# Place and moment of the sums of squares, and the moment of the residual loads, in a Mamba-2 mixer with a ternary feed-forward layer

### What does this kernel compute?

```python
proj = hidden_states @ in_proj_w.T                 # 2048 -> gate 4096, hbc 4352, dt 64
gate, hbc, dt = jnp.split(proj, [INTER, INTER + CONV_DIM], axis=-1)
hbc = jax.nn.silu(causal_conv4(hbc) + conv_b)      # -> hs, Bm, Cm
dt = jax.nn.softplus(dt + dt_bias)
# state = state * exp(dt * A) + dt * x * B;  y = C . state + D * hs
y = y * jax.nn.silu(gate)
var = jnp.mean(y * y, axis=-1, keepdims=True)      # over the 4096 channels
y = y * jax.lax.rsqrt(var + EPS) * norm_weight
mixer = y @ out_proj_w.T
x = _layernorm(x + mixer)                          # x here is the residual
x = _layernorm(x + ffn(x))
```

### Which lines change?

The squares of blocks 0 to 30 go into the place of `y_b[31]`, the last block's y, which is not written before block 31; those of block 31 keep the old buffer. That buffer lies on the accumulator of the convolution's second half, so two waits on the sums of squares go. The sum of squares of block b - 2 moves on TensorE from behind "H" 1 to behind "H" 3. SyncE waits, ahead of the eight residual loads, until the fourth block of output weights has landed (`unit_in[3], 3` is the landing of weight block 3, counted from 0).

```diff
-    ysq_t = at(139272, T, BF16)
+    ysq_t = [y_b[31]] * 31 + [at(139272, T, BF16)]
...
             group("H", b, 1)
-            if b >= 2:
-                square_sums(b - 2)
             group("H", b, 2)
             states(b - 1)
             group("H", b, 3)
+            if b >= 2:
+                square_sums(b - 2)
             group("G", b, 0)
...
                     v.wait_ge(silu_s, b, 1)
-                    v.wait_ge(sq_mm, b - 1) if b else None
+                    v.wait_ge(sq_mm, b - 1) if b == 31 else None
...
                     if q >= 2 and b >= 2:
                         s.wait_ge(y_v, b - 2, "y2")
-                        s.wait_ge(sq_mm, b - 2)
...
             s.wait_ge(y_v, b, "y2")
             s.wait_ge(sq_mm, b - 1) if b else None
-            se.square(ysq_t, y_b[b]).then_inc(sq_s.mark(b), 1)
+            se.square(ysq_t[b], y_b[b]).then_inc(sq_s.mark(b), 1)
...
     def ffn_sync(ye, y):
         y.wait_ge(proj_mm, ("G", 31, 1))
+        y.wait_ge(unit_in[3], 3)
         for tt in range(NTT):
             ye.dma_start(out=r_t[tt], in_=x_tok_d[tt * 128:(tt + 1) * 128, :]).then_inc(resid_in[tt].mark(0), 16)
```

More of the change, by code:

```diff
@@ L372, in square_sums @@
             for c in range(8):
-                mm = te.matmul(pb[7][:, c:c + 1], ysq_t[:, c * 128:(c + 1) * 128], ones_c, start=(b == 0 and c == 0),
+                mm = te.matmul(pb[7][:, c:c + 1], ysq_t[b][:, c * 128:(c + 1) * 128], ones_c, start=(b == 0 and c == 0),
                                stop=(b == 31 and c == 7))
```

### What does the profiler show before the change?

How to read it: one execution, slowest core, us unless ns; L and a number is a source line. 1 busy time by engine, 2 the same in 40 slices (tenths; PEclk the granted TensorE clock), 3 DMA queues, 4 the chain that set the end, 5 groups by cost and what they waited for, 6 DMA issues and landing times.

```text
span 2572.4 us, 37636 instructions; the slowest of 8 cores (2561.3 to 2572.4 us)
## 1 busy us (share of the span) xinstructions
PE 2355.1 (92%) x12880; PEld 1143.1 (44%) x12880; DVE 1379.1 (54%) x2002; ACT 1046.2 (41%) x1048; POOL 386.3 (15%) x445
## 2 busy tenths in 40 slices
PE   4699999999999995999359999999998999999998
PEld 1355555455555552444124444444443444444443
DVE  1667677677677672334515667750004776772223
ACT  0466656566655661001443444442222444444220
POOL 1032342242332331000210000000000000000000
PEclk8899999999999997999679999999999999999999
DMA  9345435434435337654136444456765544446633
GB/s 150 64 74 84 102 74 94 92 75 100 86 76 102 82 74 202 99 82 82 82 66 113 84 84 94 85 104 139 150 136 111 90 91 83 89 92 151 139 71 131
DMA packets 62263, 256.06 MB, mean 100 GB/s; under 512 B 7040, under 2 KB 15680, under 8 KB 40448
## 3 DMA queue, kind: packets, MB, share of 16 engines
q0 software_dynamic: 29712, 160.80, 37.6%
q1 hardware_dynamic: 32368, 92.87, 12.2%
HBM read 388.95 MB, written 25.49 MB: 161 GB/s over the span
## 4 chain that ended last, share of the span: by engine, by line
PE 65%; DMA 12%; DVE 9%; ACT 6%; issue 4%; POOL 2%; DVEq 0%; SPq 0%; ACTq 0%; POOLq 0%
PE pb L500 24%; PE pb L555 13%; PE pb L316 7%; DMA space<-a_dram 7%; PE pb L454 6%; PE pw L555 4%; PE pw L500 4%; PE pb L494 2%; DVE space L636 2%; PE pw L454 2%; DMA space<-wip 2%; DMA space<-x_q 2%; POOL space L1299 2%; DVE space L685 2%; DVE space L671 1%
## 5 line engine op out<-in xcount | busy, mean ns | idle before, releaser
L316 PE MATMUL pb<-space 128*128 128x512 bf16 (+1 forms) x3184 | 715.9, 382 | 11.4 <-DMA space<-wip 11.1
L500 PE MATMUL pb<-space 128*128 128x512 f16 x2880 | 633.8, 380 | 12.4 <-ACT space L1193 11.2
L316 PEld LDWEIGHTS pb<-space 128*128 128x128 bf16 x3184 | 306.1, 99 | 368.1 <-issue 28.5
L1172 ACT ACTIVATE space<-space 128x4096 f16<-128x4096 bf16 x96 | 345.6, 3605 | 270.2 <-DMA space<-wd 232.8
L500 PEld LDWEIGHTS pb<-space 128*128 128x128 f16 x2880 | 282.0, 98 | 354.3 <-issue 16.4
L1299 POOL TENSOR_SCALAR space<-space 128x128 f32<-128x128 f32 x256 | 278.9, 1089 | 598.2 <-ACT space L1082 581.7
L555 PE MATMUL pb<-space 128*128 128x512 f16 x1536 | 336.6, 379 | 0.0
L636 DVE SCALAR_TENSOR_TENSOR space<-space 128x1024 f32<-128x1024 bf16 x201 | 257.9, 1283 | 15.2 <-DVE space L636 0.9
L1180 ACT ACTIVATE space<-space 128x512 f16<-128x512 f32 x128 | 80.6, 630 | 430.8 <-DVE space L850 430.8
L555 PEld LDWEIGHTS pb<-space 128*128 128x128 f16 x1536 | 150.3, 98 | 181.2
L454 PE MATMUL pb<-space 128*128 128x512 bf16 x672 | 150.4, 384 | 29.5 <-DMA space<-wop 29.1
(11 more groups left out here) (171 smaller groups left out, 2408.7 us busy)
## 6 DMA issues: line engine op xcount, KB each, us to landing
space<-wgu POOLq DMA_DIRECT2D x64, 1024.0 KB, 8.4
space<-wip POOLq DMA_DIRECT2D x33, 1024.0 KB, 10.6
space<-a_dram SPq DMA_DIRECT2D x64, 512.0 KB, 9.1
space<-wd POOLq DMA_DIRECT2D x32, 1024.0 KB, 8.4
space<-wop POOLq DMA_DIRECT2D x16, 1024.0 KB, 11.1
space<-x_q POOLq DMA_DIRECT2D x4, 2048.0 KB, 49.7
space<-dec_dram SPq DMA_DIRECT2D x32, 256.0 KB, 7.3
space<-x_tok SPq DMA_DIRECT2D x8, 1024.0 KB, 22.0
```

The source lines that it names most:

```text
L316: mm = te.matmul(out[:, 0:n], wv[:, k, lo:lo + 128], x_f[:, k, t0:t0 + n], start=(k == 0), stop=(k == NKC - 1))
L500: mm = te.matmul(bank[:, :], lhs[:, k, off:off + 128], rhs[:, k, :], start=(start and k == 0), stop=(stop and k == 7), skip_group_check=no ...
L1172: se.sign(slot_f16[slot_of(n)], slot_bf[slot_of(n)]).then_inc(wsign.mark(n), 1)
```

### How fast was the old version?

| | before |
|---|---|
| time, median of 3 runs | 2581.77 us (2579.26 to 2583.2) |
| profiled execution, time | 2574.25 us |
| profiled execution, span of its slowest core | 2572.4 us |
| TensorE busy with matmuls | 2355.1 us, 92% |
| VectorE, ScalarE, GpSimd busy | 54%, 41%, 15% |
| chain that ended last, by engine | PE 65%, DMA 12%, DVE 9%, ACT 6%, issue 4% |
| of it, decay broadcasts (`a_dram`) | 7% |
| output weights (`wop`), median from issue to landing | 11.1 us |
| residual tiles (`x_tok`), median from issue to landing | 22.0 us |

### What was expected?

The prediction took a block loop without matmuls through the decay broadcast, and TensorE in turn, to bound the mixer. From 2581.8 it took 7 (squares) and 4.5 (output weights), added 3 (late residuals): 2573 us, range 2562 to 2583.

### What happened to the run time?

Run time stayed within half a per cent, up by 0.29%.

The changed kernel took 2590.28 us in the median, against 2581.77 us before: the ratio is 1.0029, with a 95% interval of 1.0016 to 1.0042. It is slower by 0.29%, and the forecast, 2573 us, was on the other side. The profiled execution of the changed kernel has a span of 2586.7 us on its slowest core (core 4).

What follows compares the result with a forecast made beforehand.

Steps and rivals of the forecast that it cites:

- The first output weights land sooner: End of the mixer: with residual loads moved back, first output weights land in about 11 us, not 15.04; 4 to 5 us gained.
- The late residuals cost 3 us: Output projection: residuals start near 1030, the last lands near 1077, its bank is wanted at 1070 to 1075; 3 us charged.
- The squares part gains 7 us at the handovers from loop to TensorE: Mixer: where the chain leaves the block loop for TensorE, some six times, removed waits of about 1.4 us gain 7 us.
- the 28.1 us of waits: Mixer: TensorE's 20 waits for ScalarE's sums of squares; in loop-bound blocks it would only wait later, for states' operands or scan.
- exempt some blocks: Mixer: blocks where the chain passes from loop to TensorE, some six handovers, were to gain, 7 us together.
- The strongest way to the other side: Loop keeps all the mixer's gain, late residuals hold TensorE about 10 us: 2587 us; slower by over 0.2% given 0.12.

### Why was the prediction wrong?

**The main cause.** The changed kernel is slower because the eight residual loads now start too late. They wait for the fourth block of output weights, which itself is requested only when the last y is written; on the slowest core that block landed at 1037.2 us and the residual tile that TensorE waited for last some 50 us later, at 1086.7. The output projection's second column round reaches a bank only after the eviction has added that residual, so TensorE stopped four times (7.8 + 1.3 = 9.1 us), and the chain that ended last runs through 45.44 us of a residual load. The projection took 214.3 us in the mean of the cores instead of 201.2. With that one added wait alone, the squares left as they were, the kernel had a ratio of 1.0026 (1.0016 to 1.0035) to before, against 1.0029 for the whole change; with the whole change but the loads released by the first weight block instead of the fourth, the projection took 200.3 to 201.5 us and the median was 11.3 us below the kernel with the added wait alone. Against the 13.1 us lost in the projection stand 6.5 us gained by output weights that land sooner.

**Step by step:**

- *The first output weights land sooner, 4 to 5 us gained.* Right in kind and somewhat low: landing fell from 15.04 to 9.48 us on the profiled cores, and TensorE's wait for it by 6.5 us in the mean.
- *The late residuals cost 3 us.* This is the term that failed most, and it turned the sign: 13.1 us in the mean of the cores. The danger was named and its mechanism was right, and so was the 47 us to landing (47.7 to 49.3 measured). What failed is the moment of the last landing. The fourth weight block was foreseen as requested near 1026 us and the residual loads as starting near 1030, which leaves 4 us for that block to land; it took 8.55 us on the slowest core. The eight issues then took another 4 to 5 us, which the sum left out as well. Counted from the projection's first matmul (999.8 us in the trace that the prediction read), the first residual load was issued 33.7 to 35.2 us later on the eight cores, not 30. On the slowest core the tile for which TensorE stopped last, the sixth, landed at 1086.7 us and not by 1077. Its bank was due near 1074.2, an estimate: TensorE had begun this tile's matmuls of the round before at 1060.40, and a round takes 13.81 us when nothing is late. So the 1070 to 1075 foreseen for the bank was right, and the tile was 12.5 us late where the prediction had 2 to 7.
- *The clock, which that sum put at nothing.* The 40 matmuls between and behind the stops took 15.1 us where 16 take 3.62 at the full clock, so about 6 us more. Most of this hid in the wait for the next residual: only behind the last stop, where 16 matmuls took 5.72 us, did 2.1 us of it lengthen the stage. The 16.2 us by which the projection grew on this core are 13.5 us at the sixth tile's bank, 2.1 us of clock behind it and 0.6 us ahead. By the Trainium skill, page "TensorE: Matmul & The Clock Gate", section "Wait — 56ns, not 53.3ns?", matmuls of 512 columns start 426.7 ns apart at 1.2 GHz and about 216 ns at 2.4. At the lower level this trace agrees, with 3.40 us for eight (425 ns); at the upper it has 3.62 us for sixteen (226 ns), some 5% more.
- *The squares part gains 7 us at the handovers from loop to TensorE.* It gained nothing measurable: with the squares part alone, and the residual loads issued as before, the kernel had a ratio of 1.0003 (0.9991 to 1.0014), and the mixer ended at the same time with and without it, 963.5 and 963.3 us in two traces of one chip. The first half of the argument was right, that the 28.1 us of waits would only move: 31.2 us of waits on VectorE's weighing stood there afterwards on the slowest core. The error was to exempt some blocks. Behind the removed wait the next ones stand close: VectorE's weighing follows ScalarE's copy, and the copy follows the same squares, so the state matmuls one group later wait on the same ScalarE stretch; where that wait was short (12.6 us in all, on one core of the kernel with the squares part alone), the one for the input weights was long (26.3 us). The scans of consecutive blocks began 27.1 us apart in the mean of the cores with and without the squares part. No run isolates a handover, so why they gave nothing is argued from these totals.
- *The strongest way to the other side was given as the mixer keeping all of its gain and residuals holding TensorE for 10 us, with 2587 us.* That is what happened, within 3.3 us of the time, though part of this is luck: the residuals cost 13.1 us and not 10, and the sooner output weights gave 6.5 and not 4.5. The case was given 12 in 100.

**What really holds the mixer.** The period of most blocks is a loop without matmuls: decay broadcast, exponentials, eviction, squares, copy of the transposed x, weighing, clamp, convolution, scan, next broadcast. Putting the squares behind the copy in ScalarE's order, with nothing left out, took the kernel with the squares part alone from 2567.27 to 2548.84 us, and the share of the input projection's matmuls in the chain from 4.9% to 44.4% (slowest core of each).

### What carries over to other kernels?

A load that is deferred to make room for a more urgent one gets a deadline of its own: take its landing time when everything is issued at once (here 39 to 49 us for eight tiles in all of the kernels), add the time that the releasing event itself needs to land and the time of the issues, subtract all this from the time of its first and its last use, and release it before that; the event that frees the urgent load's way (the first weight block) was early enough, a later one of the same kind was not. A wait that shows on the busiest engine is worth only what the chain through the next thing it waits for leaves; when both are fed by one stretch of a slower engine, move work out of that stretch, as the reordered squares did, and not the wait.

### What did the runs show of the hardware?

- Short stops were followed by matmuls at half the clock: behind waits of 2.17 and 3.62 us, eight matmuls took 3.40 and 3.56 us at a granted clock of 0.53, 0.43 to 0.45 us each against 0.23 at the full clock, and over 1070 to 1100 us the granted clock was 0.77 against 1.00 before. What that cost is less than it seems, as most of the slower matmuls ran while the next tile was still on its way: 2.1 us of about 6.
- The eight residual loads, 1 MB each, took 43.5 to 47.0 us to the last landing before, with three weight blocks beside them, 47.7 to 49.3 us when issued later beside others, and 39.5 to 43.7 us when issued behind the first block. The weight blocks, on the other queue, landed in 8.1 to 11.1 us in the median of every core in all three; the slowest of them took 31.0 to 32.8 us before, and 21.1 to 26.0 us in the two kernels with later residual loads. By the Trainium skill, page "DMA: Bandwidth & Descriptors", section "Queues, rings and completion order", each engine goes round the queue rows that have work, a packet at a time; that both kinds advanced side by side agrees with it, with 194 GB/s moved in 1030 to 1070 us against 108 before.
- One kernel differed by 14.7 us between the two sets of runs (2581.77 and 2567.09 us), more than any of the effects of the change: only ratios within one set could tell them apart.
